# One Block for all stages of an attention and mixture-of-experts layer: semaphores for barriers, 512-column outputs, the guard in the query rows

## What was changed

1. **One Block.** The stages hand their five programs (`Stage`) to one `nc.Block`. In place of barriers there are semaphores (`Ready`): for the guard, the flag, v, the norms, the stores of q and k, and others. SP's order at the end of attention is `heads.sync`, `ffn.sync_start` (gate_r, x of tile 2, b2 rows), `heads.sync_end` (the last `spread_sums`), `ffn.sync`.
2. **The end of `project_in`.** PE makes v of tile 6 behind q and k of tile 7, and v of tile 7 in two halves around the transposes of the maxima, into another PSUM bank. DVE's `keep_v` of tile 6 stands before the copy of `neg_guard` and that of tile 7 behind it. The memsets of `top` and the bias's maximum are earlier; ones of `v_st` are set by POOL.
3. **The guard.** Units 0 and 1 of batch 0 keep the bias column. For the other 14, DVE splits the guard into `guard_fill`, four DMAs write it into the guard rows of q in DRAM, and the exponential has no bias operand.
4. **Outputs.** `output_pieces` no longer cuts at column 256.
5. **Pads.** Nine tiles of pads cover both lists; SP writes three tiles (six DMAs) in each of batches 0 to 2, behind `load_stacks(b, 2)`. The two DMAs behind the routing are gone.
6. **Border to the experts.** `find_places` of tile 7 goes to the start of u=7, `place` of tile 7 right behind `gather(6)`, and POOL copies the bias columns of the first two expert tiles before `put_base` of tile 7.

```diff
-                while end < q + w and ((half, end) in summed) == ((half, at) in summed) and col + end - q != TT // 2:
+                while end < q + w and ((half, end) in summed) == ((half, at) in summed):
...
+        with nc.Block() as block:
+            @block.sync
+            def _(sp):
+                first.sync(sp)
+                exact.sync(sp)
+                heads.sync(sp)
+                ffn.sync_start(sp)
+                heads.sync_end(sp)
+                ffn.sync(sp)
...
+            dve.tensor_tensor(value(NEG), value(GUARD_F), value(FITS), ALU.mult).then_inc(guard_set, 1)
+            keep_v(TILES - 2, o_ps[:, :, :])
+            dve.wait_ge(guard_ps, 1)
+            dve.tensor_copy(neg_guard[:, :], slots[:, 0, 0, 0:1]).then_inc(filled, 1)
+            dve.wait_ge(filled, 1)
+            everywhere = neg_guard[:, 0:1].to_broadcast([P, P])
+            dve.tensor_copy(guard_fill[:, 0], everywhere).then_inc(ready.fill, 1)
+            dve.wait_ge(ready.fill, 1)
+            dve.tensor_tensor(guard_fill[:, 1], everywhere, guard_fill[:, 0].bitcast(F32), ALU.subtract
+                              ).then_inc(ready.fill, 1)
+            keep_v(TILES - 1, slots[:, 1])
...
+                            if before or g >= AP_UNITS:
+                                nc.scalar.activation(dst, src, ACT.Exp).then_inc(exped, 1)
+                            else:
+                                nc.scalar.activation(dst, src, ACT.Exp, bias=neg_guard[:, 0:1]).then_inc(exped, 1)
...
+                load_stacks(b, 2)
+                if after:
+                    for n in range(EXP_TILES * b // (B - 1), EXP_TILES * (b + 1) // (B - 1)):
+                        put_pads(n)
+                move_unit(b, 0)
+                load_stacks(b, 3)
...
-            sp.wait_ge(route_ok, 3)
-            gap = sp.value_load(n_first_i[:, :], min_val=0, max_val=B * T)
-            sp.wait_ge(made, 6)
-            sp.dma_start(xs_d[bass.ds(gap, TT)].rearrange("(k p) c -> p k c", p=P),
...
+            put_base(LAST_T - 1)
+            pool.wait_ge(route_ok, 2)
+            pool.wait_ge(tile.ld_b1, 16 * M)
+            expert = [pool.value_load(expert_i[0:1, j:j + 1], min_val=0, max_val=1) for j in range(2)]
+            for j in range(2):
+                own_b1(j, expert[j])
+            put_base(LAST_T)
...
+            if u == LAST_T:
+                find_places(u)
             hidden(u, 0)
             hidden(u, 1)
```

More of the change, by code:

```diff
@@ L108 @@
 SKEW = 16
+AP_UNITS = 2
 def near(step):
@@ L190, in build @@
[L190 to L195, removed]
+            q_second = held.enter_context(nc.sbuf_tensor("q_second", [P, UH // 2, T], F32R))
@@ new lines, in build @@
+            v_st = held.enter_context(nc.sbuf_tensor("v_st", [P, UNITS, KB, UH, 2 * D], F32))
+            st_ld = [ctx.enter_context(nc.semaphore(f"st_ld{i}")) for i in range(2)]
+            ready = Ready(nc, ctx)
+            first = project_in(nc, ctx, ready, slots, o_ps, ident, wp_hi, wp_lo, bp_row, v_all, shared_at, y_at, bias_t, wide, neg_guard, guard_fill, qk_d, guard_d, pad_row, rs_at,
+                               k_st, v_st, q_first, st_ld, x_tiles, w_attn, b_attn, w_proj, b_proj, rel_emb, buckets)
@@ new lines, in build @@
+            exact = exact_maxima(nc, ctx, ready, slots, o_ps, ident, bias_t, wide, qk_d, guard_d, q_first, st_ld, shared_at)
+            heads = attend(nc, ctx, ready, slots, o_ps, v_all, bias_t, neg_guard, y_t, qk_d, guard_d, k_st, v_st,
+                           [q_first, q_second], st_ld, shared_at, shared_w, shared_raw, sw1, sw2, tile, divide, rs_row,
+                           xs_d, base_d, pad_row)
+        ffn = feed_forward(nc, ctx, ready, slots, o_ps, ident, shared_w, shared_raw, shared_at, y_at, xs_d, base_d, pad_row,
+                           out.rearrange("b t c -> (b t) c"), gate_w, w1, w2, (sb2, b2), tile, divide)
@@ L757, in attend @@
+        return Stage(sync, idle, idle, vector, tensor)
+def attend(nc, keep, ready, slots, o_ps, v_all, bias_t, neg_guard, y_t, qk_d, guard_d, k_st, v_st, q_st, st_ld, shared_at,
+           shared_w, shared_raw, sw1, sw2, tile, divide, rs_row, xs_d, base_d, pad_row):
     with ExitStack() as ctx:
@@ new lines, in sync_end, with gpsimd, body @@
+        def sync_end(sp):
+            spread_sums(sp, B - 1)
+        def gpsimd(pool):
+            pool.sem_inc(y_norm, 1)
+            tile.load_b1(pool)
+            def body(b, before, after):
+                if before:
+                    divide.batch(pool, b - 1)
+            batches(pool, B - 1, body)
+            pool.wait_ge(v_in, UNITS * B)
+            pool.wait_ge(y_norm, 2)
+            tile.first_high_y(pool)
+            tile.residual(pool, 0)
+            tile.low_y(pool, 0)
+            tile.residual(pool, 1)
@@ new lines, in body @@
+                                dve.wait_ge(s_ps, SB * b + k + 1)
+                                h0 = UH * g + 2 * pair
+                                for col, w, first in near(STEPS[s]):
+                                    tile = slots[:, k % SLOTS, :, col:col + w]
+                                    ins = dve.tensor_tensor(tile, tile, bias_t[:, h0:h0 + 2, first:first + w], ALU.add)
+                                ins.then_inc(biased, 1)
+                                between(b, g, s, pair, before, after)
+                        else:
+                            for pair in range(PAIRS):
+                                between(b, g, s, pair, before, after)
```

2108 lines of the change are left out of this document (1073 added, 1035 removed).

## The computation

```python
# x: (4, 1024, 256), 16 heads of 16, all float32
q, k, v = split(x @ W_attn.T + b_attn)
att = q @ k.T / sqrt(16) + rel_emb[buckets(key - query)]      # per head
att = softmax(where(key <= query, att, -inf))
x = layernorm(x + (att @ v) @ W_proj.T + b_proj)
top1 = argmax(softmax(x @ gate_w.T))                          # 2 experts
routed = relu(masked[e] @ w1[e] + b1[e]) @ w2[e] + b2[e]      # summed over e
shared = relu(x @ sw1 + sb1) @ sw2 + sb2
out = layernorm(x + routed + shared)
```

## Where the time went without the edit

| | before |
|---|---|
| runs | 895.55 us median of 895.08, 895.55, 899.49 |
| profiled execution | 892.89 us, span 891.2 |
| PE busy | 793.1 us, 89% |
| ACT busy | 568.0 us, 64% |
| DVE busy | 516.2 us, 58% |
| POOL busy | 221.9 us, 25% |
| mean granted TensorE clock | 0.965 of full speed |

### Its profile

One profiled execution on the slowest core, in us unless ns is written; L12 is line 12 of the kernel. 1 busy time (PEld: TensorE's weight loads), 2 busy tenths in 40 slices (PEclk: granted clock), 3 DMA queues, 4 the chain that ended last, 5 costly groups with the idle time before them and its releaser, 6 DMA issues. The chain is left out here.

```text
span 891.2 us, 17132 instructions
## 1 busy us (share of the span) xinstructions
PE 793.1 (89%) x6637; PEld 587.3 (66%) x6637; DVE 516.2 (58%) x1118; ACT 568.0 (64%) x699; POOL 221.9 (25%) x177
## 2 busy tenths in 40 slices
PE   6999379888999988889589999999987999999991
PEld 5887234443444444444379999889886989999991
DVE  3666346666656766655687777774732554455452
ACT  3656269999999999999634654553433445545551
POOL 4223110000100200011255434543234033333322
PEclk9999759999999999999899999999998999999996
DMA  7799884668855866882391111101083344444300
GB/s 216 203 280 272 246 168 86 110 105 119 143 88 97 127 110 110 116 142 61 55 277 53 68 54 67 62 35 49 25 310 119 143 167 167 167 167 151 131 25 26
DMA packets 56780, 113.97 MB, mean 128 GB/s; under 512 B 7635, under 2 KB 33912, under 8 KB 54392
## 3 DMA queue, kind: packets, MB, share of 16 engines
q1 hardware_dynamic: 51896, 100.11, 47.3%
q0 software_dynamic: 4800, 12.73, 3.9%
HBM read 57.75 MB, written 32.00 MB: 101 GB/s over the span
## 5 line engine op out<-in xcount | busy, mean ns | idle before, releaser
L888 ACT ACTIVATE probs<-slots,neg_guard 128x1024 f32<-128x1024 f32 x288 | 296.8, 1128 | 18.1 <-DVE slots L959 13.1
L959 DVE TENSOR_TENSOR slots<-slots,bias_t 128x512 f32<-128x512 f32 (+1 forms) x288 | 158.9, 603 | 64.0 <-PE slots L992 61.0
L1695 DVE TENSOR_TENSOR h_lo<-h_f,h_hi 128x512 fp32r<-128x512 f32 (+1 forms) x136 | 97.9, 721 | 121.6 <-PE o_ps L1797 69.5
L1012 PE MATMUL o_ps<-probs,v_st 128*32 128x256 f32 (+1 forms) x2560 | 156.7, 368 | 0.8 <-ACT probs L888 0.8
L1519 ACT ACTIVATE h_f<-slots,b_cur 128x512 f32<-128x512 f32 (+1 forms) x72 | 47.8, 663 | 95.7 <-PE slots L1783 86.1
L1012 PEld LDWEIGHTS o_ps<-probs,v_st 128*32 128x32 f32 x2560 | 67.9, 110 | 57.6 <-issue 25.0
L992 PE MATMUL slots<-q_first,k_st 50*128 50x512 f32 (+3 forms) x384 | 73.5, 426 | 29.4 <-ACT probs L888 15.4
L1519 ACT ACTIVATE h_f<-slots,b_c 128x512 f32<-128x512 f32 x64 | 43.9, 686 | 72.5 <-PE slots L1783 66.0
L1523 ACT ACTIVATE h_hi<-h_f 128x512 fp32r<-128x512 f32 (+1 forms) x136 | 84.3, 620 | 4.3
L992 PE MATMUL slots<-q_second,k_st 50*128 50x512 f32 (+3 forms) x384 | 72.0, 412 | 15.8 <-ACT probs L888 12.7
L992 PEld LDWEIGHTS slots<-q_first,k_st 50*128 50x128 f32 x384 | 33.7, 194 | 75.0 <-ACT probs L888 50.5
(11 more groups left out here) (213 smaller groups left out, 1718.8 us busy)
## 6 DMA issues: line engine op xcount, KB each, us to landing
qk_d<-parts SPq DMA_DIRECT2D x32, 512.0 KB, 8.7
cur_hi<-experts_hi SPq DMA_DIRECT2D x9, 1024.0 KB, 4.8
cur_lo<-experts_lo SPq DMA_DIRECT2D x9, 1024.0 KB, 7.0
k_st<-qk_d SPq DMA_DIRECT2D x32, 256.0 KB
xs_sb<-xs_d SPq DMA_DIRECT2D x8, 528.0 KB, 4.5
x_in<-L_attn_x SPq DMA_DIRECT2D x8, 512.0 KB, 7.7
k_st<-qk_d SPq DMA_DIRECT2D x32, 128.0 KB
q_first<-qk_d SPq DMA_DIRECT2D x16, 256.0 KB
```

Source lines behind the costliest of these rows:

```text
L888: nc.scalar.activation(probs[:, k % PBUFS, :, 0:w], slots[:, k % SLOTS, :, 0:w], ACT.Exp, bias=neg_guard[:, 0:1]).then_inc(exped, 1)
L959: ins = dve.tensor_tensor(tile, tile, bias_t[:, h0:h0 + 2, first:first + w], ALU.add)
L1012: ins = pe.matmul(o_ps[32 * j2:32 * j2 + 2 * D, half, q:q + w], v_st[:, g, j, j2, :], probs[:, (k + j2 // 2) % PBUFS, j2 % 2, col:col + w] ...
L1695: dve.tensor_tensor(h_lo[:, n % 3, 0:w], h_f[:, q % 2, 0:w], h_hi[:, n % 3, 0:w].bitcast(F32), ALU.subtract).then_inc(hl_ok, 1)
```

## Expected

ACT (19.07 of 20 us) closely followed by PE (18.01) bounds attention; PE bounds the FFN passes. Terms -10.1 - 10.2 - 0.5 - 9.2 = -30.0 from 892.89 give 862.9, or 865.6 from the median; forecast 864, range 851 to 879.

## On the chip

New time over old: 0.973, so faster.

The changed kernel takes 872.22 us (median of four runs, 867.75 to 874.92) against 895.32 (893.09 to 899.49): a ratio of 0.973, interval 0.968 to 0.979, or some 23 us less. Its profiled execution is the shortest of the four, 867.75 us.

A forecast was written before the change was run, and what follows sets the result against it.

The forecast's parts named there:

- the experts: From shared FFN to experts: two PE holes (2.56, 4.67) and 2.0 of half clock vanish: -9.2 us; -4 if rows come late.
- The border to the attention: Between projections and attention: first exp at 107.0 instead of 117.07, -10.1 us, between -13 and -7.
- the gap behind the branch: On DVE ahead of the first bias add: the 3.05 us fetch wait after the taken branch stays.
- first exp 0.71 after the first add, as now: At the start of attention: ACT's first exp follows DVE's first bias add by 0.71 us, unchanged.
- The exps: Attention: 252 of 288 exps lose the column operand; 0.73 us a unit over 14 units, -10.2 us; upper bound 22.9.
- the 512 columns': Attention outputs over 512 columns, 1280 matmuls becoming 832: 0.0 us, bounds 0 and -12.7.
- unit 0: First unit of batch 0 in the attention: the first two units of that batch were to stay unchanged.
- The pads: Attention: 18 pad DMAs on SP, 11.6 us of traffic, covered by the 38.7 us until the stack is wanted: 0.
- The rival's mechanism: Attention: pads stop the stacks, unit 3 waits 10.6 us a batch, 32 in three batches: 897 us, chance 0.04.
- one of the prediction's own signs of being wrong: Attention: PE waiting for k_st or q_st in the third or fourth unit of a batch would show the prediction wrong.
- ACT's time goes into waits: Attention: with PE at 18.01 of 20 us, the exps give 2 us instead of 10: 872 us, chance 0.16.
- The hand-overs do not hold: Both borders: first bias add waits longer, xs_sb lands late; 5 less at the first, 4 at experts: 873, chance 0.08.

The follow-up runs named there:

- table early: Changed kernel, but ACT takes one unused exponential ahead of its wait for the bias add, loading the table early: 877.14 us, ratio 0.981.
- Column: Changed kernel, but all 288 exponentials keep the bias column: 879.85 us, ratio 0.983.
- cut at 256: Changed kernel, but the outputs are cut at column 256 again, 2560 records instead of 1664: 875.74 us, ratio 0.976.
- Sums between: Changed kernel, but SP issues the sums' DMAs between the two halves of the stack of a batch's second unit: 884.84 us, ratio 0.988.
- Pads spread: Changed kernel, but pads go out one tile behind each of three moves in a batch, not three tiles at once: 872.08 us, ratio 0.972.
- short skip: Changed kernel, but the stage DVE skips is written as a loop, so the branch passes some 60 instructions, not 290: 875.21 us, ratio 0.978.
- invert late: Changed kernel, but DVE takes the reciprocals of the last batch's sums two steps later in a batch's first unit: 888.96 us, ratio 0.993.
- best: Changed kernel with short skipped stage, early exponential table, pads one tile at a time, and sums between the halves of a stack: 869.00 us, ratio 0.969.

## Review

### Why the prediction was right, and where not

The time lies inside the range, 8 us above the forecast. Every term has the sign foreseen, but the order did not hold: the experts, third in size, gave most.

- **The border to the attention** gave 6.2 instead of 10.1 in the fastest run, and 2.7 to 4.6 in the seven other profiles. Two terms were mis-sized: the gap behind the branch was taken as the 3.05 us that the earlier trace rows show, with no transfer beside it, and is 5.5 beside the stores; and "first exp 0.71 after the first add, as now" left out the table load, which had run beside DVE's memset of `v_st`. That the branch ended at 103.2 is in part luck: the terms of the sum (guard 101.7 to 102.7, then 0.50, 1.22, 0.95 and 3.05) give the first add at 107.4 to 108.4 and not at 106.0 to 107.4; the load that ran beside the addition of v made up for this, and in only one other profile (102.38, table early) was the guard copied before 103.
- **The exps** went as worked out in steady units: middle steps 1.84 against 1.86 foreseen, units shorter by 0.79 against 0.73, PE without idle time there. (1.00 less 0.90 is 0.10 and not 0.09 an exp; it touches only the upper bound, 25 us instead of 22.9.) Column and cut at 256 show that this is the operand's doing and none of it the 512 columns'.
- **The attention as a whole** gave 7.0, not 10.2. Of it 1.1 are unit 0, which was foreseen unchanged; of the 11.1 that fourteen units at 0.79 would make, 5.9 came through. The failed step is that no wait but the known ones was priced for the faster units. DVE stood for the sums before, too (15.0 us in three batches against 16.8), and two of the three units did not show it (19.37 and 19.34); now ACT runs dry, by up to 1.3 us in the first profile and 2.1 in the second, and in the second the clock halves. Sums between removes just these long units, and puts waits of PE for the stacks in their place.
- **The pads** were "Covered: 0". The rival's mechanism came in a small size: landing 8.5 to 16 us at three tiles at once, issues held up, 1.5 to 1.6 us of PE's wait for the fourth unit's stack in each of two batches instead of 10.6 in three. That wait is one of the prediction's own signs of being wrong. Pads spread removes it.
- **The experts**: -9.7 in passes u=7 and 8 against -9.2; the run with the bias column copied late gives the larger part back. The 2.9 of pass u=7 were not taken apart: whether the earlier places or the pads gave them is not shown. A further 1.7 came in pass u=0, unnamed, and 1.0 in u=10, which is luck: that pass lasts 24.4 to 25.1 us, as before, in five of the experiments.
- **The rival "ACT's time goes into waits"** named the time, 872, but not the way: ACT's exps did get faster through, and the waits are DVE's for a DMA.
- **The rival "The hand-overs do not hold"**, 873, came true by half: the first border fell short by 3.9 us in the fastest run and by 5.5 to 7.4 in the seven others, where the rival had 5; the sorted rows were not late.

Three removals (short skip, table, pads) gave no measurable time, though each did its part in the profile. The profiles show two things that weigh as much. The first units of three batches last 19.4 to 23.7 us in the nine profiles that leave the sums and the exps alone, and their length goes with DVE's wait for the sums: where it is 5.2 to 5.7 us, ten of eleven units last 19.4 to 20.0; where it is 6.2 to 7.0, all six last 21.8 to 23.7, with stretches at half clock. And pass u=0 of the FFN is 3.4 us longer in the profile with the pads spread (and 3.7 to 3.8 in those of invert late and best). That these two hid the gains is argued, not shown: each kernel has one profile. Why the sums land sooner in one run than in another stays open.

### What to carry to other kernels

When a barrier goes, list what it had kept apart and side by side. Here the code fetch had come when the stores had drained, and the table load had run beside a memset; without the barrier the fetch met the stores and the table load stood alone on the path. When the leading engine gets faster, look for the waits that its queue of ready work used to hide, and on a clock that falls after an idle stretch count a wait of 2 us as more than 2. Small DMAs that someone waits for should not stand behind large ones in the same queue, nor an issuing engine wait for one while a large load is due.

### What the runs showed of the hardware

- **A taken branch out of reach.** Past some 290 instructions DVE stood 2.9 to 7.4 us, past some 60 only 0.2. The Trainium skill ("Runtime: NRT & Kernel Launch", section "Instruction fetch mechanics") says that a target outside the pages at hand must be fetched by DMA; the traces agree. That the price depends on what else moves was not expected: 2.9 us alone, 5.5 beside stores, 7.4 beside the loads of a stack and the shared weights.
- **The flag's load** into DVE's register took 0.54 us without traffic and 0.87 to 1.21 beside the stores; beside the first loads of a stack, in the run that waits for the stores, it took 0.55.
- **The table load** of the exponential (1.28 us) started right behind a wait that stood ahead of it as an instruction of its own (109.5 and 109.53 in the changed kernel), and ran ahead of a wait that its exponential carried itself (99.91 in table early, the guard copied at 102.38).
- **The clock** fell to 0.50 in the attention in all twelve profiles of the experiments, each time with PE standing for 1.3 to 5.2 us just before or while it fell, and stayed there for 3.4 to 13.7 us, in which PE was busy for 72% to all of the time. Not every such wait had a fall behind it: in the first profile of the changed kernel PE stood five times for 1.1 to 1.6 us without one, and in table early once for 1.62.
- **Issues of DMAs** on SP took up to 6.4 us, instead of some 0.4, when three tiles of pads were under way.
